# A graph network on one core: one-hot tiles made in pairs, codes from gathered inputs, banks that rotate over steps, and matmuls ahead of the work

### Which function is being tuned?

```
x = layernorm(x + gcn(x, W, src, dst))          # mean of x[src] @ W.T over the edges of each dst
x = layernorm(x + gru_rounds(x, edge_attr, src, dst, W_msg, b_msg, W_ih, W_hh, b_ih, b_hh))

gru_rounds, R = 2 rounds, h = x at first:
    a = concat([h[dst], h[src], e], axis=1) @ W_msg[t] + b_msg[t]
    act = segment_sum(a, dst) / max(deg, 1)
    h = gru_cell(act, h, W_ih[t], W_hh[t], b_ih[t], b_hh[t])
```

### Which lines change?

- Before, the windows of the first 125 groups were gathered from src and dst and coded; for the other 500 a combined key of all edges was computed, written to DRAM, gathered from there, transposed and taken apart. Now src and dst are gathered for all five windows, coded, and transposed as codes.
- x is loaded in two halves, after the first two gathers, and not at the start.
- The low and high one-hot tiles of a batch lie side by side, and one operation makes both.
- Units take PSUM banks in a cycle that runs on over the steps (`(it * SU + u) % 5`), and a unit waits for the one five before it, where each step began again at the first bank.
- x is transposed two blocks at a time, and its product with the first weight is taken for two blocks by a block-diagonal weight.
- Edge features are summed in shorter stretches (3, 3, 2, 2 windows) between batches of the adjacency; edge one-hots come in two parts at different places; the order in the first two steps is written out.
- The mean and variance of two blocks come from one bn_stats over interleaved blocks, without bn_aggr; the node-block chain uses fewer operations.
- The credit that lets VectorE begin one-hots is given before the second weight product, not after it.
- 14 matmuls of a constant tile (500 columns, f16) run ahead of the first search product and 8 behind it; their results are not used.
- The memset of `rows_of` moves from the start to the end of the steps.

```diff
...
+        codes = more(4 * NG, bf16).rearrange("p (g c t) -> p g c t", c=2, t=2)
+        ecode = more(SC * NS).rearrange("p (s c) -> p s c", c=SC)
+        one = [t(m * 256, bf16).rearrange("p (g k) -> p g k", k=128) for t, m in ((more, 8), (take, 8), (take, 10))]
...
-            sp.dma_start(src_i[0:P, :], src.rearrange("(p c) -> p c", c=EC)).then_inc(src_in, 16)
...
+            sp.wait_ge(kwin0_in, 2 * 16)
+            sp.dma_start(X0[0:P, 0:XHALF, :], x.rearrange("(b p) f -> p b f", p=P)[:, 0:XHALF, :]).then_inc(x_in[0], 16)
...
             pool.wait_ge(ptrs_ready, 1)
-            for win, whole in ((sw_i, src), (dw_i, dst)):
-                pool.indirect_dma_start(out=win[0:P, :], out_offset=None, in_=whole.rearrange("(n o) -> n o", o=1),
-                                        in_offset=bass.IndirectOffsetOnAxis(ap=ptr_i[0:P, 0:1], axis=0)
-                                        ).then_inc(kwin0_in, 16)
+            def gather(into, whole, j, landed):
+                pool.indirect_dma_start(out=into, out_offset=None, in_=whole.rearrange("(n o) -> n o", o=1),
+                                        in_offset=bass.IndirectOffsetOnAxis(ap=ptr_i[0:P, j:j + 1], axis=0)
+                                        ).then_inc(landed, 16)
+            gather(sw_i[0:P, 0, :], src, 0, kwin0_in)
+            gather(dw_i[0:P, 0, :], dst, 0, kwin0_in)
             pool.wait_ge(ptrs_ready, 2)
-            pool.indirect_dma_start(out=ewin_i[0:P, :], out_offset=None, in_=dst.rearrange("(n o) -> n o", o=1),
-                                    in_offset=bass.IndirectOffsetOnAxis(ap=ptr_i[0:P, 5:6], axis=0)
-                                    ).then_inc(ewin_in, 16)
+            gather(ewin_i[0:P, :], dst, 5, ewin_in)
+            for j in range(1, 5):
+                pool.wait_ge(ptrs_ready, 3 if j < 3 else 4)
+                gather(sw_i[0:P, j, :], src, j, kwin_in)
+                gather(dw_i[0:P, j, :], dst, j, kwin_in)
             pool.wait_ge(estart_ready, 1)
             load_windows(0, SS_SP, SS, False)
-            pool.wait_ge(key_out, 16)
...
+            v.memset(yparts_flat, 1.0).then_inc(yone_ready, 1)
...
+            passed(slice(0, P))
+            picks(slice(0, P))
+            passed(slice(P, 6 * P))
             def count(n):
...
             dve.wait_ge(consts, 9)
             count(0)
             pointers(0, 1)
+            picks(slice(P, 6 * P))
             count(1)
             pointers(5, 6)
-            for n in range(2, 6):
-                count(n)
-            pointers(1, 5)
+            count(2)
+            count(3)
+            pointers(1, 3)
             dve.wait_ge(est_t, 1)
             v.tensor_copy(estart_i[0:1, :], bank(0)[0:1, 0:NS]).then_inc(estart_ready, 1)
-            dve.wait_ge(consts, 27)
+            def low_codes(j):
+                ch.done(v.tensor_scalar(hw[0:P, j, :], sw_i[0:P, j, :], 1.0 / P, -(P - 1) / 2.0 / P, ALU.mult, ALU.add))
+                ch.done(v.tensor_scalar(hw[0:P, j, :], hw[0:P, j, :], MAGIC, -MAGIC, ALU.add, ALU.add))
+                ch.done(v.scalar_tensor_tensor(lo_w[0:P, j, :], hw[0:P, j, :], -float(P), sw_i[0:P, j, :],
+                                               ALU.mult, ALU.add))
+                dve.sem_inc(wcodes_ready, 1)
...
+            dve.wait_ge(consts, 26)
...
+            low_codes(slice(0, 1))
+            fifths(slice(0, 1))
+            high_codes(slice(0, 1), 1)
+            count(4)
+            count(5)
+            pointers(3, 5)
             dve.wait_ge(ewin_in, 16)
             v.tensor_copy(ewin_f[0:P, :], ewin_i[0:P, :]).then_inc(ewin_ready, 1)
...
+            def pair_stats(y, b):
+                if b + 1 < NB:
+                    two = y[0:P, b:b + 2, :].rearrange("p b f -> p f b")
+                else:
+                    two = y[0:P, b, :].unsqueeze(2).to_broadcast([P, H, 2])
+                return v.bn_stats(mv[0:P, b:b + 2, :].rearrange("p b s -> p (b s)"), two)
...
                 ch.add(v.tensor_scalar(rnode[0:P, sl], S[:, :, 2 * H], 1.0, None, ALU.max))
-                ch.done(v.tensor_scalar(gsum[0:P, 0:n, :], S[:, :, H:2 * H], 1.0 / LO, None, ALU.mult))
-                ch.add(v.reciprocal(rnode[0:P, sl], rnode[0:P, sl]))
-                v.tensor_tensor(gsum[0:P, 0:n, :], gsum[0:P, 0:n, :], S[:, :, 0:H], ALU.add).then_inc(gcn_done, 1)
+                ch.wait()
+                ch.done(v.reciprocal(rnode[0:P, sl], rnode[0:P, sl]))
+                v.tensor_tensor(gsum[0:P, 0:n, :], S[:, :, 0:2 * H], rnode[0:P, sl].unsqueeze(2).to_broadcast([P, n, 2 * H]),
+                                ALU.mult).then_inc(gcn_done, 1)
                 dve.wait_ge(gcn_done, i + 1)
-                ch.wait()
-                for k in range(n):
-                    b = 2 * i + k
-                    ch.add(v.scalar_tensor_tensor(X0[0:P, b, :], gsum[0:P, k, :], rnode[0:P, b:b + 1], X0[0:P, b, :],
-                                                  ALU.mult, ALU.add))
-                ch.wait()
-                for k in range(n):
-                    ch.add(v.bn_stats(gst[0:P, k, :], X0[0:P, 2 * i + k, :]))
-                ch.wait()
-                for k in range(n):
-                    ch.add(v.bn_aggr(mv[0:P, 2 * i + k, :], gst[0:P, k, :]))
-                ch.wait()
+                ch.done(v.tensor_tensor(X0[0:P, sl, :], X0[0:P, sl, :], gsum[0:P, 0:n, 0:H], ALU.add))
+                ch.done(v.scalar_tensor_tensor(X0[0:P, sl, :], gsum[0:P, 0:n, H:2 * H], 1.0 / LO, X0[0:P, sl, :],
+                                               ALU.mult, ALU.add))
+                ch.done(pair_stats(X0, 2 * i))
                 dve.sem_inc(gvar_ready, 1)
...
+                if (0, 3) <= at <= (1, 3):
+                    y_rest(6 * it + i - 3)
                 if at == (0, 5):
-                    y_rest(2)
-                    y_rest(3)
+                    dve.wait_ge(kwin_in, 8 * 16)
+                    low_codes(slice(1, 5))
                 if at == (1, 0):
-                    y_rest(4)
+                    fifths(slice(1, 5))
                 if at == (1, 1):
-                    y_rest(5)
-                    y_rest(6)
-                if at == (1, 5):
-                    dve.wait_ge(win_t, 3)
-                    low_codes(slice(P, NG), bank(4, 4 * P))
-                if at == (2, 0):
-                    high_codes(slice(P, NG))
+                    high_codes(slice(1, 5), 4)
...
-                for two, codes in ((one_lo[i % 3], lo2), (one_hi[i % 3], hi2)):
-                    v.tensor_tensor(
-                        two[:, 0:m, 0:KW].rearrange("p g (k t) -> p g k t", t=2),
-                        codes[:, bass.ds(it * SG + first, m), :].unsqueeze(2).to_broadcast([128, m, KW // 2, 2]),
-                        iota_k[:, 0:KW].rearrange("p (k t) -> p k t", t=2).unsqueeze(1).to_broadcast([128, m, KW // 2, 2]),
-                        ALU.is_equal).then_inc(one_ready, 1)
-            def one_es(it, ns):
+                v.tensor_tensor(
+                    one[i % 3][:, 0:2 * m, 0:KW].rearrange("p g (k t) -> p g k t", t=2),
+                    codes[:, it * SG + first:it * SG + first + m, :, :].rearrange("p g c t -> p (g c) t").unsqueeze(2
+                        ).to_broadcast([128, 2 * m, KW // 2, 2]),
+                    iota_k[:, 0:KW].rearrange("p (k t) -> p k t", t=2).unsqueeze(1).to_broadcast([128, 2 * m, KW // 2, 2]),
+                    ALU.is_equal).then_inc(one_ready, 1)
+            def one_es(it, k):
                 if it:
-                    dve.wait_ge(e_used, it * SS)
-                for k in range(0, ns, 5):
-                    v.tensor_tensor(one_e[:, k:k + 5, :, :],
-                                    ecode[:, bass.ds(it * SS + k, 5), :].unsqueeze(3).to_broadcast([128, 5, SC, SD]),
-                                    iota_d.unsqueeze(1).unsqueeze(1).to_broadcast([128, 5, SC, SD]),
-                                    ALU.is_equal).then_inc(onee_ready, 1)
+                    dve.wait_ge(e_used, (it - 1) * SS + k + 5)
+                v.tensor_tensor(one_e[:, k:k + 5, :, :],
+                                ecode[:, it * SS + k:it * SS + k + 5, :].unsqueeze(3).to_broadcast([128, 5, SC, SD]),
+                                iota_d.unsqueeze(1).unsqueeze(1).to_broadcast([128, 5, SC, SD]),
+                                ALU.is_equal).then_inc(onee_ready, 1)
             def build_step(it, ng, ns):
                 for i in range(6):
                     checks(it, i)
                     one_hots(it, i, ng)
-                    if i == 2:
-                        one_es(it, ns)
+                    if i == 1:
+                        one_es(it, 0)
+                    if i == 3 and ns > 5:
+                        one_es(it, 5)
...
+            def warm(n):
+                for _ in range(n):
+                    mm(bank(5, WARM), yparts_flat[:, 0:128], yparts_flat[:, 0:WARM], start=True, stop=True)
+            def find(n, j):
```

(167 more changed lines are left out.)

179 lines of the change are left out of this document (62 added, 117 removed).

### Where does the old version spend its time?

One profiled execution on the slowest core, in us unless ns is written; L12 is line 12 of the kernel. 1 busy time (PEld: TensorE's weight loads), 2 busy tenths in 40 slices (PEclk: granted clock), 3 DMA queues, 4 the chain that ended last, 5 costly groups with the idle time before them and its releaser, 6 DMA issues.

```text
span 374.2 us, 8301 instructions
## 1 busy us (share of the span) xinstructions
PE 319.7 (85%) x3034; PEld 255.9 (68%) x3034; DVE 228.6 (61%) x616; ACT 149.7 (40%) x327; POOL 36.7 (10%) x85
## 2 busy tenths in 40 slices
PE   0968998889889889888988986896999999999950
PEld 0537887879889889888988985454555656666640
DVE  2639230699879888999888643323444442455583
ACT  1124333356655753665466465531222221111411
POOL 6400401010110110011001000111110100000001
PEclk9999999999889889999988988998999999999985
DMA  5450112041242251344224200000000000000012
GB/s 106 112 153 25 42 59 70 2 142 56 87 142 58 86 140 60 100 130 136 64 86 142 73 2 0 0 2 0 2 0 1 2 1 2 0 0 2 0 42 50
DMA packets 24563, 20.35 MB, mean 54 GB/s; under 512 B 9488, under 2 KB 23601, under 8 KB 24524
## 3 DMA queue, kind: packets, MB, share of 16 engines
q1 hardware_dynamic: 18674, 14.99, 14.1%
q0 software_dynamic: 1856, 3.80, 3.6%
q10 hardware_dynamic: 3994, 1.03, 1.3%
HBM read 18.78 MB, written 1.01 MB: 53 GB/s over the span
## 4 chain that ended last, share of the span: by engine, by line
PE 68%; DVE 15%; ACT 9%; issue 3%; DMA 3%; POOL 0%; DVEq 0%; SPq 0%; ACTq 0%; PEldq 0%
PE PS L1252 16%; PE PS L1261 12%; PE PS L1222 11%; PE PS L1336 9%; PE PS L1377 5%; PE PS L1381 4%; ACT big L1042 3%; PE PS L1242 3%; ACT X L1021 2%; PE PS L1392 2%; DVE rdeg L716 2%; DMA big<-in_dst,big 2%; DVE work L782 1%; PE PS L1366 1%; PE PS L1233 1%
## 5 line engine op out<-in xcount | busy, mean ns | idle before, releaser
L1042 ACT ACTIVATE big<-PS 128x500 f16<-128x500 f32 (+2 forms) x163 | 83.6, 571 | 67.5 <-PE PS L1222 67.0
L716 DVE TENSOR_TENSOR rdeg<-work,rdeg 128x1008 bf16<-128x1008 bf16 (+1 forms) x127 | 81.9, 684 | 20.8 <-PE PS L1222 11.8
L1336 PE MATMUL PS<-big,work 125*128 125x500 f16 (+1 forms) x350 | 69.2, 350 | 0.0
L1252 PE MATMUL PS<-work 128*64 128x25 f32 x1000 | 66.7, 223 | 0.0
L1252 PEld LDWEIGHTS PS<-work 128*64 128x64 f32 x1000 | 64.1, 145 | 3.2 <-issue 0.9
L1336 PEld LDWEIGHTS PS<-big,work 125*128 125x128 f16 x350 | 31.9, 96 | 32.0 <-issue 0.3
L1222 PE MATMUL PS<-rdeg 128*128 128x125 bf16 x401 | 38.8, 250 | 15.3 <-ACT big L1042 10.8
L1261 PE MATMUL PS<-work,big 125*125 125x129 f16 x625 | 51.1, 251 | 0.0
L1261 PEld LDWEIGHTS PS<-work,big 125*125 125x125 f16 x625 | 49.6, 168 | 0.0
L1222 PEld LDWEIGHTS PS<-rdeg 128*128 128x128 bf16 x401 | 29.5, 113 | 21.2 <-ACT big L1042 8.4
L835 DVE TENSOR_TENSOR work<-work,PS 125x256 f32<-125x256 f32 (+1 forms) x14 | 5.5, 392 | 52.2 <-ACT work L1126 52.1
(11 more groups left out here) (204 smaller groups left out, 310.3 us busy)
## 6 DMA issues: line engine op xcount, KB each, us to landing
work<-in_edge_attr SPq DMA_DIRECT2D x101, 128.0 KB, 2.3
work<-in_edge_attr POOLq DMA_DIRECT2D x24, 128.0 KB, 2.9
X<-in_x ACTq DMA_DIRECT2D x1, 781.2 KB
out<-work SPq DMA_DIRECT2D x1, 500.0 KB
out<-work SPq DMA_DIRECT2D x1, 250.0 KB
big<-in_dst SPq DMA_DIRECT2D x1, 207.5 KB
big<-in_src SPq DMA_DIRECT2D x1, 207.5 KB
key_scratch<-big SPq DMA_DIRECT2D x1, 207.5 KB
```

The source lines that it names most:

```text
L716: v.tensor_tensor(two[:, 0:m, 0:KW].rearrange("p g (k t) -> p g k t", t=2), codes[:, bass.ds(it * SG + first, m), :].unsqueeze(2).to_broad ...
L1042: act.activation(a3_unit(it, u, n), bank(UBANK[u % 5], n * P).rearrange("p (g s d) -> p s g d", g=n, d=GD), ACT.Copy).then_inc(unit_free, 1)
L1252: ins = mm(PS[H:128, 5, s * SD:(s + 1) * SD], ering[:, s, c, :], one_e[:, s, c, :], start=(c == 0), stop=(c == SC - 1))
L1336: ins = mm(bank(S % 2, w), parts[S // NT][0:P, s, :], a3_tile(t, s)[0:P], start=(s == 0), stop=(s == NB - 1))
```

### How long did it take before?

| | |
|---|---|
| time before, median of 3 runs | 375.33 us (373.6 to 375.4) |
| profiled execution | 375.83 us, span 374.2 us |
| mean granted clock of TensorE | 0.939 |
| busy: TensorE, VectorE, ScalarE, GpSimd | 319.7, 228.6, 149.7, 36.7 us |
| chain that ended last, by engine | PE 68%, DVE 15%, ACT 9%, issue 3%, DMA 3% |
| L716, one-hots in `rdeg` and in `work` | 81.9 and 18.5 us, 127 and 25 operations |
| L1252, edge features on TensorE | 66.7 us, 1000 products |

### What happened to the run time?

The edit saved 8.0% of the run time.

The changed kernel takes 344.89 us (median of 4 runs, 344.3 to 345.41), before 375.37 us; the ratio is 0.9197 (95% interval 0.9165 to 0.9229). The forecast was 339 us, 326 to 355.

What follows compares the result with a forecast made beforehand. It took TensorE and VectorE as both nearly filling a steady step, with a gap at its end waiting for ScalarE. 375.3 - 22 (steps) - 2.5 (earlier start) - 11 (first two steps) - 1 (idle products) gives 339 us, range 326 to 355.

Steps and rivals of the forecast that it cites:

- The gap at the step's end goes, and the clock stays up: Adjacency steps until 225 us: most of TensorE's wait for ScalarE goes, 11.4 us at mostly full clock against 13.6, saving 22 us.
- The rotating banks and the shorter edge stretches are what takes the gap away: Adjacency steps: banks going round over turns and edge windows in shorter stretches take most of the gap at each step's end.
- VectorE must get shorter too: Adjacency steps: six VectorE operations fewer save 0.7 us a step, the shorter node-block chain some 0.4.
- The first adjacency product comes 2.5 us sooner: Head: the first one-hots no longer wait for the second weight product, so the adjacency starts some 2.5 us sooner.
- The first two steps lose 11 us: First two steps, until 82 us, mostly at lower clock: no 8 us stall, half the transposes, upper clock in step 1; 11 us.
- The stall of TensorE at 74 us: Head: coding from gathered windows was to remove this 8 us stall, within the 11 us for the first two steps.
- the second step was expected at the upper clock: Head: the second step, step 1 counted from 0, ought to run at the upper clock; part of the 11 us.
- The idle products, issued only to raise the clock, give 1 us: Start of the kernel: they may keep the clock up, but gappy f32 weight work follows, so only 1 us.
- The forecast's counter-case: Eight more gathers and later x delay step 0 by 15 us, steps stay 13.7, head 10 us more low clock: 385 us; slower 0.03.

### Why was the prediction right, and where it missed?

The main cause: the steps that build the adjacency, from the third on, got 18.8 us shorter because TensorE no longer stands still at a step's end for a PSUM bank (a part of the memory that TensorE writes to) that ScalarE empties late, and so hardly ever falls to its lower clock there. With the cycle of the banks, TensorE's order and the places of the node-block work and of the edge one-hots all put back as before the kernel took 365.0 us (373.95 for the kernel before on the same chip), against 344.9 with the whole change, and in the traces these steps took 145.4 us against 125.1; its granted clock from 100 to 180 us was 0.88 against 0.98, a mean over time at 2.4 and at 1.2 GHz, and TensorE waited 7.6 us for ScalarE in a hundred microseconds, where the changed kernel doesn't wait for it at all. Of the rest of the gain, 12.4 us lie in the head, all that comes ahead of the third step; no run took its parts from one another. The Trainium skill ("TensorE: Matmul & The Clock Gate", "A second HAM failure mode: psum-queue depth-cycling") tells of the same thing, a TensorE that idles briefly between groups while PSUM banks are cycled, and whose clock then oscillates between the two levels; these traces agree, with a granted clock of 0.88 with the wait, 0.98 in the changed kernel, and 1.00 where 0.4 us a step of it was left.

Point by point:

- **The gap at the step's end goes, and the clock stays up.** Right, and the largest term. The forecast step of 11.4 us was measured as 11.5. The gain was put at 22 us and measured as 18.8: the term was mis-sized (13.6 less 11.4 us over ten and a half steps would even be 23). The average of 13.6 us before was taken over a stretch that includes the long end of the last half step; the ten full steps took 13.1 us, since at three step ends the clock did not fall. And one step in the change (from 116 us) still runs partly at the lower clock, behind a VectorE that is 0.6 us late.
- **The rotating banks and the shorter edge stretches are what takes the gap away.** They are enough together (344.5 us with the third part undone), but neither is needed: with only the banks put back the kernel took 343.9 us, with only the order put back 344.2. Whether either does it alone wasn't run. The third part, which the prediction did not name as a cause, does most of it alone: work of the node blocks was moved in the step, and with it a normalisation of 0.65 us on ScalarE that stood between the two evacuations at the step's end. With the banks and the order old and these moves kept the kernel took 348.7 us, and its steps 128.7 us against 125.1 with the whole change and 145.4 with all three undone. That among the moves it was the normalisation is read from the chain of waits, where it stands between the two evacuations; no run moved it alone.
- **VectorE must get shorter too.** Partly. Making the low and the high one-hot tiles in one operation saves six operations and 0.9 us a step (0.7 was forecast), and with two operations a batch the whole kernel took 349.0 us, about 5 us more, 3.9 of them in these steps. But VectorE was not a limit equal to TensorE's wait: with banks, order and places old it made no difference whether the operation was merged (365.0 us) or not (364.1). The 11.90 us busy of 12.4 that spoke for such a limit were those of one step of the kernel before; another had 10.86 of 13.7.
- **The first adjacency product comes 2.5 us sooner.** Right: 29.87 became 27.48 us.
- **The first two steps lose 11 us.** Near: 10.0. By the traces half the transposes, codes made earlier and a clock that is up from 38 to 41 and from 45 to 58 us carried it (before, it rose at about 72 us); no run took these apart. The stall of TensorE at 74 us was not simply removed, though: 4.3 us of coding, 512 wide, now sit in the chain between 45 and 58 us. And the second step was expected at the upper clock, but the clock is low from 58 to 65 us: its mean from 58.00 to 70.39 us is 0.72.
- **The idle products, issued only to raise the clock, give 1 us.** Wrong in sign: without them the kernel took 341.8 us, beside 343.9 and 344.2 us on the same chip for two close variants with them. The difference is small, and one of its four runs, at 344.67 us, lies within their ranges. The clock is up behind them, but it falls again during the small f32 products that follow: the first two weight products take 0.49 us at 16.45 us, and the same two of the second round 0.80 us at 22.12. And they hold the first search product to 10.27 us, where its input is ready at 7.43, so the first gather is issued at 12.47 us and not at 10.31. The trace without them is 3.2 us ahead at the third step: 0.2 at the first adjacency product, 1.4 in a wait of TensorE ahead of the second transposes of x (1.6 us at 37.56 us with them), and some 1.3 right behind it, where the clock falls again with them and not without. Why the wait is longer stays open: the first half of x is issued 2.5 us later, but with the idle products the wait also varies, from 1.0 to 3.6 us, and no run took the causes apart.

The forecast's terms added up to 36.5 us. The spans differ by 31.6: 3.2 us less in the steps (18.8 for 22), 2.1 less in the head (12.4 for 14.5, the idle products' 1 us among them), 0.5 more in the rounds. The medians differ by 30.5. The forecast's counter-case, a first step held back 15 us by eight more gathers and later x, did not come: the first two steps became 10.0 us shorter, and what is left of it is at most that wait of 1.6 us.

### What carries over to other kernels?

A short wait of TensorE that recurs can cost about twice its length, as the products behind it run at the lower clock (here 1.1 us of waits a step and, where the clock fell, 1.3 us more: a step of 13.7 us and not 12.4): look for the chain's pieces just ahead of the slow products, and for small work of the evacuating engine that stands between two evacuations. When several parts of a change cover the same wait, undoing one at a time shows nothing; undo them together before saying that they don't matter, and keep one at a time before saying that each is enough. Look at the stretch that a part works in as well as at the whole time, for another stretch can hide or feign a difference of several us. Products that are issued only to raise the clock had better not stand ahead of real work that is ready; here the level that they brought was gone before the long work began.

### What did the runs show of the hardware?

- Short waits can go with the lower clock. With waits of TensorE of 0.4 us a step (4.3 us over ten) the granted clock was 1.00 from 100 to 180 us; with about 1.1 us a step in two pieces (7.6 us in 14 pieces) it was 0.88. The size alone doesn't settle it: in the kernel before, the same 1.1 us came ahead of the lower clock in most steps, and yet it was 1.00 from 150 to 186 us.
- The granted clock that the profile shows isn't to be trusted before its first change. The kernel before shows 1.00 from 29.87 to 62.07 us, while forty edge products take 4.39 us there and 2.44 us later, which is the lower level; the changed kernel, whose idle products bring an early change, shows 0.56 from 27.48 to 39.14 us. So the mean clock of 0.939 before and 0.924 after doesn't mean a slower TensorE. The Trainium skill ("TensorE: Matmul & The Clock Gate", "Seeing it yourself") warns that the recorded events have been unreliable and wants them checked against another measure; the durations here bear that out.
- In the kernel before the lower clock lasted through 32 us in which TensorE hardly paused, mostly on f32 products (busy for 31.81 of 32.20 us); it rose at about 72 us, behind the f16 products of the first node blocks. In the changed kernel it rose at 38 us, behind one-hot products and f32 products of x with the first weight. No run here took the kinds of product apart.
